# A four-tile in-place ring in the last feed-forward, and spread transposes with four inputs in the output stage

**Profile.** How to read it: one execution, slowest core, us unless ns; L and a number is a source line. 1 busy time by engine, 2 the same in 40 slices (tenths; PEclk the granted TensorE clock), 3 DMA queues, 4 the chain that set the end, 5 groups by cost and what they waited for, 6 DMA issues and landing times. The chain is left out here.

```text
span 3981.1 us, 53450 instructions; the slowest of 8 cores (3961.5 to 3981.1 us)
## 1 busy us (share of the span) xinstructions
PE 3235.1 (81%) x19724; PEld 1398.3 (35%) x19724; DVE 1322.8 (33%) x1894; ACT 1940.5 (49%) x2213; POOL 230.5 (6%) x223
## 2 busy tenths in 40 slices
PE   3999999999774776699996875799966299989883
PEld 1333333333221343244443343344422144444431
DVE  5332233323145724522222725422333320012335
ACT  3899999999950473212112473212222212214455
POOL 1000000000000500000001500000011200000000
PEclk9999999999997967899998977899987699989886
DMA  8000000000004003642134003632133340040015
GB/s 222 10 9 9 1 9 9 9 1 1 1 27 116 18 3 85 148 70 41 28 106 102 18 1 109 140 59 38 43 132 132 129 75 17 33 174 1 1 37 196
DMA packets 73746, 235.04 MB, mean 59 GB/s; under 512 B 10776, under 2 KB 15256, under 8 KB 71704
## 3 DMA queue, kind: packets, MB, share of 16 engines
q1 hardware_dynamic: 57976, 155.34, 11.9%
q0 software_dynamic: 15520, 76.29, 9.9%
HBM read 214.56 MB, written 76.02 MB: 73 GB/s over the span
## 5 line engine op out<-in xcount | busy, mean ns | idle before, releaser
L354 ACT ACTIVATE p_at<-p_ps_s,p_m8v 128x1024 bf16<-128x1024 f32 x1024 | 1030.0, 1310 | 2.1 <-PE p_ps_s L294 1.8
L970 PE MATMUL p_ps<-HT,p_w 128*128 128x512 bf16 (+1 forms) x2816 | 616.0, 381 | 26.1 <-DMA p_w<-f_w 25.7
L294 PE MATMUL p_ps_s<-p_qz,p_kT 64*128 64x512 bf16 x2048 | 402.0, 380 | 71.9 <-ACT p_at L354 38.0
L970 PEld LDWEIGHTS p_ps<-HT,p_w 128*128 128x128 bf16 (+1 forms) x2816 | 273.7, 97 | 367.9 <-issue 38.4
L1009 ACT ACTIVATE p_gball<-p_ps,p_b1v 128x512 bf16<-128x512 f32 (+1 forms) x176 | 120.7, 687 | 484.8 <-PE p_ps L970 484.7
L990 PE MATMUL p_ps<-p_w2sb,p_acts 128*128 128x512 bf16 (+1 forms) x1408 | 336.4, 394 | 3.7 <-DVE p_acts L1053 3.7
L1053 DVE SCALAR_TENSOR_TENSOR p_acts<-p_ps,p_b1v,p_gball 128x512 bf16<-128x512 f32 (+1 forms) x176 | 131.7, 750 | 516.3 <-ACT p_gball L1009 516.3
L294 PEld LDWEIGHTS p_ps_s<-p_qz,p_kT 64*128 64x128 bf16 x2048 | 126.3, 92 | 274.1 <-issue 274.1
L568 PE MATMUL p_ps_qk<-p_wqkv,HT 128*128 128x512 bf16 x512 | 166.4, 409 | 64.9 <-DMA p_wqkv<-f_wqkv 64.9
L990 PEld LDWEIGHTS p_ps<-p_w2sb,p_acts 128*128 128x128 bf16 (+1 forms) x1408 | 138.2, 101 | 196.4 <-issue 62.6
L279 PE MATMUL p_ps_p<-HT,p_w 128*128 128x512 bf16 x512 | 192.3, 395 | 17.5 <-DMA p_w<-l_w_qkv 14.1
(11 more groups left out here) (206 smaller groups left out, 3674.7 us busy)
## 6 DMA issues: line engine op xcount, KB each, us to landing
p_w<-f_w POOLq DMA_DIRECT2D x44, 512.0 KB, 5.1
p_xt<-s_xr SPq DMA_DIRECT2D x32, 512.0 KB, 6.3
p_qf<-s_xr SPq DMA_DIRECT2D x62, 256.0 KB, 4.3
s_xr<-p_sq SPq DMA_DIRECT2D x62, 256.0 KB, 3.5
p_w2sb<-f_w POOLq DMA_DIRECT2D x2, 5632.0 KB, 41.4
p_xt<-x SPq DMA_DIRECT2D x16, 512.0 KB, 4.5
s_xr<-p_xn POOLq DMA_DIRECT2D x16, 512.0 KB, 5.2
s_s<-p_otile SPq DMA_DIRECT2D x16, 512.0 KB, 2.6
```

The costliest lines, as they stand in the source:

```text
L294: m = e.matmul(ps_s[hp][:, i * 512:(i + 1) * 512], kT[b][r:r + 64, kt * 128:(kt + 1) * 128], qz[b][hp][r:r + 64, qc * 512:(qc + 1) * 512], ...
L354: e.activation(at[s % RING][:, hp * 1024:(hp + 1) * 1024], ps_s[hp][:], AF.Exp, bias=m8v[:], scale=float(32 ** -0.5)).then_inc(S["ex"], 1)
L970: m = e.matmul(ps[n % 3][0:sz, h * 512:(h + 1) * 512], wb[:, h * 1024 + k * 128:h * 1024 + k * 128 + sz], hT[k][:, tc * 512:(tc + 1) * 512 ...
```

**Timings so far.**

| | us |
|---|---|
| measured time, median of 3 runs (lowest, highest) | 4003.16 (3997.05, 4252.13) |
| profiled execution, its own time | 3982.68 |
| profiled execution, span of the slowest core | 3981.1 |
| spans of all eight cores | 3961.5 to 3981.1 |
| TensorE busy | 3235.1 (81%) |
| ScalarE busy | 1940.5 (49%) |
| VectorE busy | 1322.8 (33%) |
| GpSimd busy | 230.5 (6%) |

**Computes.**

```python
# layer 0
xn = _layernorm(x, axis=-1)
s = _L0_attn_ref(xn, ...)
g = _silu(_L0_ffn_ref(xn, ...))   # its last step: x = x + h @ w2 + b2, h = a * gelu(g)
x = x + s * g
# layer 1
xn = _layernorm(x, axis=-1)
s = _L1_attn_ref(xn, L1_attn_QK, L1_attn_VO)
g = _silu(_L1_ffn_ref(xn, ...))
x = x + s * g

# inside _L1_ffn_ref
gf = _global_net(x.mean(axis=1, keepdims=True), ...)
out = x
for _ in range(3):
    tf = _coupling_net(out, ...)      # four layers 1024-1024-512-256-1, sigmoid at the end
    coupling = 0.1 + adaptive_range * (0.7 * gf + 0.3 * tf - 0.5) * 2.0
    out = out + coupling * _twist(out)   # (o_r, o_i, p_r, p_i) -> (p_r, -p_i, -o_r, o_i)
```

**Change tried.** In the last feed-forward the two residual and the two x1 buffers become one ring of four tiles, each used in place from the residual's load to the x1 store. SyncE now loads the residual two tiles ahead: in step t it stores x1 of tile t-2, then waits for the cast and the sum of tile t-2, loads s and x of tile t, and then the residual of tile t+2. In the output stage VectorE has four bfloat16 buffers for the twisted tiles, writes all four of a chunk and only then copies the four transposed tiles out of PSUM; TensorE transposes one tile behind each of the four chunks of layer 2, in place of four tiles after them.

```diff
--- before.py
+++ after.py
@@ -864,7 +864,7 @@
         M = Mem(nc, ctx, pfx, ["ldv", "cst", "ga", "ge", "act", "om", "xl0", "xl1", "xo", "xb", "tp", "he", "st0", "st1",
-                               "sl", "x1", "dv", "var", "rt", "xn", "sx0", "sx1", "eps"],
+                               "sl", "x1", "dv", "var", "rt", "xn", "sx0", "sx1", "eps", "xl2", "xl3", "st2", "st3"],
                 pool, ["w2l"] + [f"w1{i}" for i in range(WB)] + (["sn0", "sn1", "ac", "gst"] if last else []))
@@ -879,6 +879,7 @@
         tp = [M.ps(f"tp{i}", [128, 1024], BF16) for i in range(2)]
+        R = xt + xo
         if last:
@@ -911,26 +912,33 @@
         def combine_sync(e):
+            def residual(t):
+                if t >= 4:
+                    e.wait_ge(S["xn"], t - 3)
+                    e.wait_ge(S[f"st{t % 4}"], 16 * (t // 4))
+                e.dma_start(out=R[t % 4][:], in_=io["xN"][t * 128:(t + 1) * 128, :]).then_inc(S[f"xl{t % 4}"], 16)
+
+            for t in range(2):
+                residual(t)
+            e.wait_ge(S["ga"], NH * 4)
             for t in range(NT):
...
                 if t >= 2:
-                    e.wait_ge(S["x1"], t - 1)
-                e.dma_start(out=xt[b][:], in_=io["xN"][rows, :]).then_inc(S[f"xl{b}"], 16)
-                if t == 0:
-                    e.wait_ge(S["ga"], NH * 4)
-                if t >= 2:
+                    u = t - 2
+                    e.wait_ge(S["x1"], u + 1)
+                    e.dma_start(out=io["x1_o"][u * 128:(u + 1) * 128, :], in_=R[u % 4][:]).then_inc(S[f"st{u % 4}"], 16)
                     e.wait_ge(S["xb"], t - 1)
...
                 e.dma_start(out=x0t[b], in_=io["x_i"][rows, :]).then_inc(S[f"sx{b}"], 16)
-                if t >= 2:
-                    e.dma_start(out=io["x1_o"][(t - 2) * 128:(t - 1) * 128, :], in_=xo[b][:]).then_inc(S[f"st{b}"], 16)
+                if t + 2 < NT:
+                    residual(t + 2)
             for t in range(NT - 2, NT):
                 e.wait_ge(S["x1"], t + 1)
-                e.dma_start(out=io["x1_o"][t * 128:(t + 1) * 128, :], in_=xo[t % 2][:]).then_inc(S[f"st{t % 2}"], 16)
-            for b in range(2):
-                e.wait_ge(S[f"st{b}"], 16 * NT // 2)
+                e.dma_start(out=io["x1_o"][t * 128:(t + 1) * 128, :], in_=R[t % 4][:]).then_inc(S[f"st{t % 4}"], 16)
+            for b in range(4):
+                e.wait_ge(S[f"st{b}"], 16 * NT // 4)
 
@@ -1019,7 +1027,7 @@
                             e.wait_ge(S["xo"], t + 1)
-                            e.activation(xt[t % 2][:], xt[t % 2][:], AF.Silu).then_inc(S["sl"], 1)
+                            e.activation(R[t % 4][:], R[t % 4][:], AF.Silu).then_inc(S["sl"], 1)
                         if 0 <= t - 1 < NT:
@@ -1071,24 +1079,23 @@
                 if t < NT:
-                    b = t % 2
-                    e.wait_ge(S[f"xl{b}"], 16 * (t // 2 + 1))
-                    e.tensor_tensor(xt[b][:], xt[b][:], b2bc[:], ALU.add).then_inc(S["cst"], 1)
+                    r = R[t % 4]
+                    e.wait_ge(S[f"xl{t % 4}"], 16 * (t // 4 + 1))
+                    e.tensor_tensor(r[:], r[:], b2bc[:], ALU.add).then_inc(S["cst"], 1)
                     e.wait_ge(S["cst"], t + 1)
                     e.wait_ge(S["om"], t + 1)
-                    e.tensor_tensor(xt[b][:], ps[t % 3][:], xt[b][:], ALU.add).then_inc(S["xo"], 1)
+                    e.tensor_tensor(r[:], ps[t % 3][:], r[:], ALU.add).then_inc(S["xo"], 1)
                 if 0 <= t - 1 < NT:
                     u, b = t - 1, (t - 1) % 2
+                    r = R[u % 4]
                     e.wait_ge(S["sl"], u + 1)
                     e.wait_ge(S[f"sx{b}"], 32 * (u // 2 + 1))
-                    dv.done(e.tensor_tensor(xt[b][:], xt[b][:], s0t[b], ALU.mult))
-                    if u >= 2:
-                        e.wait_ge(S[f"st{b}"], 16 * (u // 2))
+                    dv.done(e.tensor_tensor(r[:], r[:], s0t[b], ALU.mult))
                     e.wait_ge(dv.sem, dv.n)
-                    e.tensor_tensor(xo[b][:], x0t[b], xt[b][:], ALU.add).then_inc(S["x1"], 1)
+                    e.tensor_tensor(r[:], x0t[b], r[:], ALU.add).then_inc(S["x1"], 1)
                     e.wait_ge(S["x1"], u + 1)
                     for h in range(2):
-                        dv.done(e.bn_stats(bst[:, h * 6:(h + 1) * 6], xo[b][:, h * 512:(h + 1) * 512]))
+                        dv.done(e.bn_stats(bst[:, h * 6:(h + 1) * 6], r[:, h * 512:(h + 1) * 512]))
                     if u >= 2:
@@ -1099,7 +1106,7 @@
                     e.wait_ge(dv.sem, dv.n)
-                    e.tensor_scalar(s0t[b], xo[b][:], mv[b][:, 0:1], rt[b][:], ALU.subtract, ALU.mult).then_inc(S["xn"], 1)
+                    e.tensor_scalar(s0t[b], R[u % 4][:], mv[b][:, 0:1], rt[b][:], ALU.subtract, ALU.mult).then_inc(S["xn"], 1)
 
@@ -1274,7 +1281,7 @@
         ut = [M.sb(f"ut{i}", [128, D]) for i in range(2)]
-        ob = [M.sb(f"ob{i}", [128, D], BF16) for i in range(2)]
+        ob = [M.sb(f"ob{i}", [128, D], BF16) for i in range(4)]
         s1t, x1t = [[M.sb(f"{n}{i}", [128, D]) for i in range(2)] for n in ("s1t", "x1t")]
@@ -1344,15 +1351,13 @@
 
-            def turn(q):
-                for t in range(4):
-                    n = q * 4 + t
-                    e.wait_ge(S["ob"], n + 1)
-                    if n >= 2:
-                        e.wait_ge(S["he"], n - 1)
-                    for c in range(ND):
-                        mm = e.transpose(tp[n % 2][:, c * 128:(c + 1) * 128], ob[n % 2][:, c * 128:(c + 1) * 128], identb[:])
-                    mm.then_inc(S["tp"], 1)
+            def turn(n):
+                e.wait_ge(S["ob"], n + 1)
+                if n >= 2:
+                    e.wait_ge(S["he"], n - 1)
+                for c in range(ND):
+                    mm = e.transpose(tp[n % 2][:, c * 128:(c + 1) * 128], ob[n % 4][:, c * 128:(c + 1) * 128], identb[:])
+                mm.then_inc(S["tp"], 1)
 
@@ -1399,8 +1404,8 @@
                         layer2(i - 1, m)
-                if 0 <= i - 2 < 8:
-                    turn(i - 2)
+                        if 0 <= i - 2 < 8:
+                            turn((i - 2) * 4 + m)
                 if 0 <= i - 1 < NQ:
@@ -1557,16 +1562,14 @@
                     if q < 8:
-                        if n >= 2:
-                            e.wait_ge(S["tp"], n - 1)
+                        if n >= 4:
+                            e.wait_ge(S["tp"], n - 3)
                         if q >= 4:
...
                             base = xa[:, n * D:(n + 1) * D]
-                        twisted(n, ob[n % 2], base).then_inc(S["ob"], 1)
-                        if t:
-                            evict(n - 1)
+                        twisted(n, ob[n % 4], base).then_inc(S["ob"], 1)
                     else:
@@ -1574,7 +1577,8 @@
                 if q < 8:
-                    evict(q * 4 + 3)
+                    for t in range(4):
+                        evict(q * 4 + t)
                 else:
```

**Estimate beforehand.** The last feed-forward was taken as bound by a closed loop, about 15 us a tile once the residual leaves, TensorE not binding first. Savings 75 + 27 + 8 = 110 us from 4003 gave 3893 us, range 3858 to 3936.

**Effect.** Faster: a run takes 3.0% less time than it did.

The changed kernel takes 3879.34 us (median of 4 runs, lowest 3873.08), the kernel before 4000.11 us (4 runs, lowest 3984.14). The ratio is 0.9701 with a 95% interval of 0.9663 to 0.9738, so the change saves about 3%, some 120 us. Runs in which the cores of a die showed a lower granted clock and took longer (one of each kernel, at 4252 and 4155 us, and four of six of the first experiment) are left out of the ratio and of the experiments' times. The profiled executions took 3982.68 and 3875.21 us, 107.5 us apart.

A forecast was written before the change was run, and what follows sets the result against it.

The forecast's parts named there:

- 75 us in the last feed-forward: Last feed-forward: residual's landing and two adds leave the loop, saving 14 x 5.4 = 75 us.
- 27 + 8 us in the output stage: Output stage: nearly all 27.3 us of TensorE's waits for twisted tiles go; a clock that holds adds 8 us.
- The loop left over: Last feed-forward: s and x 0.5 + 5.4 us, VectorE 5.5 us, GpSimd 3.5 us, about 15 us a tile.
- The way to the other side: Last feed-forward: s and x land in 8 us, loop 17.6 us, time about 3935 us; within 2% had chance 0.18.
- its own terms (40, 27 and 8 us): Savings if s and x land in 8 us: 40 us last feed-forward, 27 us output-stage waits, 8 us clock.
- The waits: Output stage: TensorE's 27.3 us of waiting for twisted tiles within the four transposes should nearly all go.
- The clock: Output stage: eight matmuls behind the transposes regain full rate, some 2 us per chunk, half counted: 8 us.

The follow-up runs named there:

- the first experiment: Changed kernel with the residual loaded one tile ahead instead of two, the ring of four kept: 3933.4 us (two runs).

**Why the prediction was right.**

The forecast was 3893 us, a gain of 110 us made of 75 us in the last feed-forward and 27 + 8 us in the output stage; 3879 us were measured, and the two stages gained 66.5 and 43.3 us. Direction and causes held; two terms were off, one by 8.5 us too much and the other by 8.3 us too little. That the two stages together gained 109.8 us, against 110 us forecast, is luck.

**Main cause in the feed-forward: the landing of the residual was a part of a closed loop, and loading it two tiles ahead took it out.** Before, each tile's residual was issued behind s, x and a store, only after GpSimd had summed the tile two back, and VectorE stood 162.0 us waiting for it; now it does not wait for it at all, and the stage takes 272.9 us in place of 339.4 us. With the lead undone and the ring kept, the stage took 324.0 us: 51 of the 66.5 us are the lead's. The other 15.4 us came without the lead, with the in-place ring and the store's new place behind the residual. With the lead undone the residual was issued 0.4 us sooner behind s than before the change and landed in 6.6 us, where it took 7.1 us: 0.9 us in each of 13 gaps is 11 us, which fits, but the ring and the store's place were not run apart.

**The loop left over: 15 us were forecast, 15.3 us measured.** It was read ahead as the issue and landing of s and x, VectorE's 5.5 us and GpSimd's 3.5 us, and these are the parts that the trace after shows. When the load of x alone was moved ahead of the wait, the stage fell further, from 272.9 to 248.8 us, so the landing of s and x is what closes this loop.

**The mis-sized term there: 75 us for 66.5 us.** It took 14 periods at 5.4 us each, but only the gaps between issues of s from the third on repeat, 13 of them, and they shrank by 5.12 us (20.40 to 15.28 us). The count makes up more of the miss (5.4 us) than the size of a gap.

**The way to the other side did not come.** It held that s and x would land in 8 us because the shorter period crowds the transfers, and that the time would be 3935 us; with all its own terms (40, 27 and 8 us) that sum is 3928 us. x landed 5.2 us after its issue, where it took 5.4 us before, while the mean DMA rate in the loop rose from 134 to 175 GB/s.

**Main cause in the output stage: TensorE no longer waits for twisted tiles, and its clock no longer falls behind those waits.** On the slowest cores a chunk went from 30.7 to 25.2 us between the starts of layer 3. Of these 5.5 us, 3.35 us are the two waits (2.18 and 1.17 us), 1.7 us layer 3 at full rate (3.62 to 1.89 us), 0.8 us two tiles' transposes (1.01 to 0.61 us each) and 0.2 us the layer-1 matmuls behind (3.79 to 3.62 us for the first 16); 0.6 to 0.75 us is lost again, since layer 3 now comes sooner and waits for the last GELU. The waits were sized rightly, 27 us for eight chunks. The clock was the mis-sized term: 8 us were counted, as half of what layer 3 could give, and the slower transposes and layer-1 matmuls were left out; the parts just listed make it 8 x 2.7 = 22 us on these cores, less 5 us for the new wait.

**What of the output change was needed.** With four inputs but all transposes in one run the stage took 408.5 us; with the transposes spread but only two inputs, 404.7 us; with both, 406.7 us, where it was 450.0 us before. Either alone is enough. The run of transposes with a wait of only 0.5 us kept layer 3 at 1.89 us, so the run alone does not cost the clock. The waits in it can: before the change layer 3 took 3.62 us behind waits of 2.18 and 1.17 us on core 0, but on cores 5 and 7 it stayed at 1.89 us in two of eight chunks with waits as long. What decides this is not shown.

**What to carry to other kernels.**

Where an engine waits in every tile, follow the chain until it comes back to itself: the period is the sum of what lies on that loop, and a transfer that needs nothing from the loop leaves it as soon as it is issued a tile sooner. Take the period from the gaps over the whole stage and count the gaps that repeat, not the tiles. When a wait of TensorE goes, look also at how long the matmuls right behind it take, for there the clock can give back a second gain.

**What the runs showed of the hardware.**

- On the slowest core of the kernel before, TensorE's clock was at its lower level (1.2 GHz) as soon as the first transposes behind a wait of 2.18 us, which itself came behind two tiles of transposes: 1.01 us for eight, where 0.61 us is the rate at 2.4 GHz. It stayed there through layer 3, and the granted clock over the chunk was 0.89. With one wait of 0.5 us at the same place, transposes and layer 3 both ran at full rate.
- The length of the wait alone does not settle it. On core 5 of the kernel before, waits of 2.18 and 1.57 us at the same place left the transposes at 0.61 us and layer 3 at 1.89 us. In the second product of the changed kernel, on one core, eight transposes took 0.61 us behind a wait of 2.63 us and 1.01 us behind one of 2.75 us.
- The landing of one DMA depends on its place in a group issued within 1.8 us: s, x, residual and store, 512 KB each, landed 3.4, 5.2, 6.6 and 7.3 us after their own issues. The Trainium skill, "DMA: Bandwidth & Descriptors", "Two DMAs through the same engine are not ordered", says that within one queue of one DMA engine descriptors start in order and are pipelined; the order of these landings agrees. In other places the same transfers took other times: x 7.2 to 7.5 us when it was issued fourth, the residual 5.6 to 5.8 us second and 7.0 us fourth. Moving x out of the second place did not leave s its 3.4 us: s then took 4.9 us.
